# Storing the split q and k part by part: a DRAM layout with the parts as an outer dimension

## The chip, the cores and the metric

The kernel runs on one core of a Trainium2 chip. The metric is the device time of one execution in microseconds (us). TensorE, VectorE, ScalarE and GpSimd compute; SyncE issues most of the DMAs, which run on 16 DMA engines of the core. SBUF is the on-chip memory of 128 partitions (rows), PSUM the memory that TensorE writes, DRAM the memory outside.

## What is computed

One transformer block on x of shape (8, 1024, 256), float32. With 16 heads of 16 elements:

```python
x = x + attention(layernorm(x))
q, kv = xn @ Wq, xn @ Wkv                 # k and v are the same projection
q, kv = rotary(q) * 16 ** -0.5, rotary(kv)
out = softmax(q @ kv.T) @ kv              # per sequence and head
attention = out @ Wout + bout
x = x + experts(layernorm(x))             # 8 experts, each takes its top 1024 of the 8192 tokens
```

The change lies between the projection and the attention. Its output is the same.

## The kernel before

The program runs in stages, one after the other: `project`, `attend`, `finish`, then the choice of tokens and the experts. Each engine has its own instruction stream; semaphores order them. SyncE's stream is written out by hand and is strictly in order: an instruction that waits holds all behind it.

**The projection.** It walks over 64 tiles of 128 tokens, 8 tiles a sequence, two sequences a pass, as a software pipeline in which each step of a tile runs some tiles behind the one before: statistics on VectorE, centring on ScalarE (lag 5), TensorE turns the tokens (6) and multiplies with the weights (7), VectorE rotates (8), GpSimd adds (9), TensorE turns the result back (10), and at the end (11) the result is cut into two parts. ScalarE rounds it to the high part (L339, `high_done`), VectorE takes the rest as the low part (L266, `low_done`). Both go into `parts`, in SBUF [128 rows, 2 sequences, 4, 2 parts, 1024]: a row is one element of one of 8 heads, the 4 are q and k times two chunks of 8 heads. ScalarE also copies the values (L340).

When a sequence is complete, SyncE stores it (`store`, L174 to L185): four DMAs of 1 MB for the parts, each row with its two parts in one run of 8 KB, and one DMA for the values. Around these stand the loads of x for the next pass (L170), four of 512 KB per pass. `parts` has room for two sequences: before ScalarE writes the first tile of a later sequence it waits until the stores of the sequence two before it have landed (L336, L337). In ScalarE's stream the centring and the copies of later tiles stand behind this wait.

After sequence 5 SyncE issues the first loads of attention, for pairs 0 to 2 (`load_first`), and then the stores of sequences 6 and 7. `stored` (L213 to L217) waits for all stores.

**The attention.** It runs over 64 pairs of heads, in three buffers. `load` (L502) brings q and k of a pair two pairs ahead: per head 48 rows of q, the two parts and the high part again, and 48 rows of k, so that one product over 48 rows gives high x high, low x high and high x low. Per head these are four DMAs, of 128, 64, 128 and 64 KB. The 128 KB one for k (L517) reads each high row twice in a row. TensorE computes scores for the maxima (`a_sm`) ahead of the pair, VectorE reduces them, turns them into rows (L782), and SyncE sends them through DRAM into two further rows of q (L535, L542), for the first pair ScalarE does it with eight small DMAs (L531). Then TensorE computes the scores proper (`a_st`), ScalarE the exponentials, and TensorE multiplies with the values.

Three other DMAs of this stage matter below for their shapes. L606 (`a_den`) reads from DRAM four contiguous runs of 2 KB, 64 KB apart, into 128 SBUF rows of 64 B. L617 (`a_rrep`) reads four rows of 2 KB, each repeated 16 times, into 64 SBUF rows. L623 (`attended_normalised`) writes 32 SBUF rows of 2 KB to DRAM in two interleaved blocks of 16; it is issued twice per pair.

Of the kernel before, what the change touches and what calls it, by code (L numbers as in the profile page):

```python
# [16 lines left out]
F32 = mybir.dt.float32  # L17
# [9 lines left out]
B, N, D = 8, 1024, 256  # L27
H, DH = 16, 16
# [7 lines left out]
CUTS = 2  # L36
# [63 lines left out]
def project(nc, ctx, own, x, w_qkv, rot_cos, rot_sin, ident_d, parts_dram, v_dram):  # L100


    SEQS = 2
    STEP = SEQS * TILES
    PASSES = B // SEQS
# [23 lines left out]
    parts = mem.sb("p_parts", [P, SEQS, 4, CUTS, N], F32R)  # L129
# [6 lines left out]
    parts_out = [a.sem(f"p_parts_out{s}") for s in range(SEQS)]  # L136
# [28 lines left out]
    def sync(sp, load_first):  # L165
        def load(it, g):
            if past(it):

                sp.wait_ge(xc_done, it * STEP + ((g + 1) * GROUP - STEP))
            sp.dma_start(xb[:, g * GROUP:(g + 1) * GROUP],  # L170
                         x_v[bass.ds(it * GROUPS + g, 1)].rearrange("o p i d -> p (o i) d")).then_inc(x_in[g], 16)

        def store(it, s):

            done = it * STEP + (s + 1) * TILES
            sp.wait_ge(high_done, done)
            sp.wait_ge(low_done, done)
            for c in range(4):
                kind, chunk = c // 2, c % 2
                sp.dma_start(  # L180
                    parts_dram[kind, bass.ds((it * SEQS + s) * H + chunk * 8, 8)].rearrange("h d u n -> (h d) (u n)"),
                    parts[:, s, c].bitcast(F32).rearrange("p u n -> p (u n)")).then_inc(parts_out[s], 16)
            sp.wait_ge(values_done, done)
            sp.dma_start(v_dram[bass.ds(it * SEQS + s, 1)].rearrange("o r p n -> p (o r) n"),
                         values[:, s].rearrange("p r i h e -> p r (i h e)")).then_inc(v_out[s], 16)  # L185

        def body(it):

            load(it + 1, 0)
            if past(it):  # L190
                store(it - 1, 1)
            load(it + 1, 1)
            load(it + 1, 2)
            store(it, 0)
            load(it + 1, 3)

        load(0, 0)
        sp.dma_start(w[:], w_qkv.rearrange("(c p) n -> p c n", p=P)).then_inc(consts_in, 16)
        sp.dma_start(ident[:], ident_d).then_inc(consts_in, 16)
        sp.dma_start(cosb[:], rot_cos).then_inc(consts_in, 16)  # L200
        sp.dma_start(sinb[:], rot_sin).then_inc(consts_in, 16)
        for g in range(1, GROUPS):
            load(0, g)
        for it in range(PASSES - 1):
            body(it)
        store(PASSES - 2, 1)
        sp.wait_ge(parts_out[0], 16 * 4)
        sp.wait_ge(v_out[0], 16)
        load_first(sp)
        for s in range(SEQS):  # L210
            store(PASSES - 1, s)

    def stored(sp):  # L213

        for s in range(SEQS):
            sp.wait_ge(parts_out[s], 16 * 4 * PASSES)
            sp.wait_ge(v_out[s], 16 * PASSES)  # L217

    def banks_free(pe):
# [96 lines left out]
    def scalar(act):  # L316
        def centre(it, k, n):
            act.wait_ge(mv_done, n - n % GROUP + GROUP)
            if past(n, 2):

                act.wait_ge(xT_done, n - 1)
            nc.scalar.activation(xc[:, k % 2], xb[:, k], ACT.Identity, bias=mv[:, k, 0:1], scale=-1.0
                                 ).then_inc(xc_done, 1)

        def turned_tokens(it, k, n):
            act.wait_ge(xT_done, n + 1)
            if past(n, 2):

                act.wait_ge(q_done, n - 1)
            nc.scalar.copy(xcT[:, k % 2], ps_xT[:, k % 2, 0:DC]).then_inc(xcT_done, 1)  # L330

        def back(it, k, n):
            s, i = k // TILES, k % TILES
            if i == 0 and past(it):

                act.wait_ge(parts_out[s], 16 * 4 * it)  # L336
                act.wait_ge(v_out[s], 16 * it)  # L337
            act.wait_ge(rT_done, n + 1)
            nc.scalar.copy(parts[:, s, :, 0, i * P:(i + 1) * P], ps_rT[:, k % 2]).then_inc(high_done, 1)  # L339
            nc.scalar.copy(values[:, s, :, i],  # L340
                           rot[:, k % 2, D:2 * D].rearrange("p (r h d) -> p r h d", h=2, d=DH)
                           ).then_inc(values_done, 1)

        def body(j):
            for stage, lag in ((centre, CENTRE), (turned_tokens, TURN), (back, BACK)):
                n = tile(j, lag)
                if n:
                    stage(*n)

        steps(body, BACK)  # L350
# [42 lines left out]

HEAD_ROWS = 64
DATA_ROWS = 3 * DH
QK_RUNS = 2


def attend(nc, ctx, own, parts_dram, v_dram, max_dram, o_dram, rden_dram, on_dram):
# [13 lines left out]
    qb = a.sb("a_q", [P, 3, N], F32R)  # L413
    kb = a.sb("a_k", [P, 3, N], F32R)
# [22 lines left out]
    qk_in = [a.sem(f"a_qk_in{i}") for i in range(3)]  # L437
# [20 lines left out]
    drained = a.sem("a_drained")  # L458
    pv_done = a.sem("a_pv_done")
    evac_done = a.sem("a_evac_done")  # L460
    QK_LOADS = 2 * 2 * QK_RUNS

    class Pair:

# [37 lines left out]
    def load(sp, q):  # L502
        if not (q.p is not None and q.p < 3):

            sp.wait_ge(filled, (q.n - 2) * FILLS)
            sp.wait_ge(v_placed, q.n - 2)
        sp.dma_start(v_raw[:, q.buf].rearrange("p i h e -> p (i h e)"),
                     v_dram[bass.ds(q.n, 1)].rearrange("o p n -> (o p) n")).then_inc(v_in[q.buf], 16)
        for h in range(2):
            both = slice(HEAD_ROWS * h, HEAD_ROWS * h + CUTS * DH)  # L510
            third = slice(both.stop, both.stop + DH)
            q_parts, k_parts = [parts_dram[kind, bass.ds(q.n * 2 + h, 1)] for kind in range(2)]
            sp.dma_start(qb[both, q.buf, :].bitcast(F32),
                         q_parts.rearrange("o d u n -> (o d u) n")).then_inc(qk_in[q.buf], 16)
            sp.dma_start(qb[third, q.buf, :].bitcast(F32),
                         q_parts[:, :, 0].rearrange("o d n -> (o d) n")).then_inc(qk_in[q.buf], 16)
            sp.dma_start(kb[both, q.buf, :].bitcast(F32),  # L517
                         k_parts[:, :, 0].rearrange("o d n -> (o d) n").unsqueeze(1).to_broadcast([DH, CUTS, N])
                         ).then_inc(qk_in[q.buf], 16)
            sp.dma_start(kb[third, q.buf, :].bitcast(F32),  # L520
                         k_parts[:, :, 1].rearrange("o d n -> (o d) n")).then_inc(qk_in[q.buf], 16)

    def first_max_rows(eng):
        q = Pair(0, 0, 0)
# [148 lines left out]
    def tensor(pe, banks_free):  # L673
# [37 lines left out]
        def maxima(q, v, slot, h):  # L711

            qt, kc = v // 2, v % 2
            if v == 0 and h == 1:
                pe.wait_ge(qk_in[q.buf], (q.turn + 1) * 16 * QK_LOADS)
            rows = head_rows(h, DATA_ROWS)
# [1196 lines left out]

def block_kernel(nc, t, out):

    parts = nc.dram_tensor("qkv_parts", (2, B * H, DH, CUTS, N), F32).ap()
    values = nc.dram_tensor("values", (B, PAIRS, P, TILES * 2 * DH), F32).ap()
    maxima = nc.dram_tensor("turned_maxima", (NP, P, 32), F32).ap()
    o = nc.dram_tensor("attended", (NP, 2, HALVES, 2 * DH, CHUNK), F32).ap()
# [74 lines left out]
```

## Time and profile before

| what | value |
|---|---|
| median of 3 runs | 2133.21 us (2126.17 to 2133.75) |
| profiled execution | 2133.75 us, span of its instructions 2131.9 us |
| projection, by the timeline | 0 to 175 us |
| first pair's maxima and hand-over | 175 to 204 us |
| attention | 204 to about 1500 us |
| finish, choice, experts | about 1500 to 2131.9 us |

The span is the time from the first to the last instruction of the profiled execution. Busy shares are of the span; a matmul's end is modelled. A share of the DMA engines is the mean over all 16, so 0.13 can be two engines that are always busy. In the DMA view, packets are counted by size; a DMA's data packets are its contiguous runs.

### The profile page before, as it was taken

What the parts mean: (1) busy time and instruction counts of PE and PEld (TensorE: products, weight loads), DVE (VectorE), ACT (ScalarE), POOL (GpSimd) and SP (SyncE); (2) the same over time, 40 slices, a digit from 0 to 9 for tenths busy, and PEclk for the clock granted to TensorE, in tenths of its full rate; (3) what the DMA queues carried; (4) which work ended last, traced back from release to release, by engine and by line L of the source; (5) the groups of instructions that cost most, each with busy time, mean ns of one, the idle gap of its engine ahead of it and who ended that gap; (6) DMA issues with size and microseconds to landing.
All of it is one profiled execution on the core that took longest, in us unless ns stands there. A gap on an engine that the chain in (4) does not pass through costs nothing. (4 is left out here: it accounts for less than half of the span.)

```text
span 2131.9 us, 52718 instructions
## 1 busy us (share of the span) xinstructions
PE 1977.2 (93%) x16620; PEld 1028.9 (48%) x16620; DVE 1889.4 (89%) x3093; ACT 1473.5 (69%) x2778; POOL 563.2 (26%) x767
## 2 busy tenths in 40 slices
PE   7997999999999999999999999999996159999998
PEld 4553333333333333333333333333585148999997
DVE  8998899999999999999999999997487778888863
ACT  4662788888888888888888888888542034444443
POOL 4661010101101101111011011111484016555653
PEclk9996899999999999999999999999997569999999
DMA  4887232222222222222222222223493024434332
GB/s 166 311 307 231 57 89 77 86 73 82 86 69 88 79 76 86 74 81 86 69 87 81 74 88 76 78 87 123 135 336 129 24 81 93 93 83 107 85 68 28
DMA packets 163531, 225.60 MB, mean 106 GB/s; under 512 B 52115, under 2 KB 120054, under 8 KB 159350
## 3 DMA queue, kind: packets, MB, share of 16 engines
q1 hardware_dynamic: 142694, 198.86, 29.7%
q0 software_dynamic: 12288, 17.05, 4.7%
q10 hardware_dynamic: 8464, 8.67, 1.2%
q8 instruction: 40, 0.66, 0.1%
q14 instruction: 45, 0.37, 0.1%
HBM read 130.35 MB, written 94.09 MB: 105 GB/s over the span
## 5 line engine op out<-in xcount | busy, mean ns | idle before, releaser
L764 DVE TENSOR_REDUCE a_mx<-a_sm 128x2 f32<-128x1024 f32 x1024 | 1234.0, 1221 | 45.9 <-PE a_sm L717 29.6
L851 ACT ACTIVATE a_prob<-a_st 128x512 f32<-128x512 f32 x2048 | 1113.3, 597 | 198.8 <-PE a_st L686 167.0
L717 PE MATMUL a_sm<-a_k,a_q 48*128 48x512 f32 x2048 | 758.5, 459 | 10.0 <-DVE a_mx L764 8.4
L686 PE MATMUL a_st<-a_q,a_k 50*128 50x512 f32 x2048 | 759.6, 452 | 2.5 <-DMA a_q<-a_mrow 1.7
L704 PE MATMUL a_pv<-a_prob,a_v 128*32 128x256 f32 x8192 | 659.0, 394 | 23.4 <-ACT a_oraw L858 20.5
L686 PEld LDWEIGHTS a_st<-a_q,a_k 50*128 50x128 f32 x2048 | 307.9, 186 | 428.8 <-ACT a_prob L851 419.4
L704 PEld LDWEIGHTS a_pv<-a_prob,a_v 128*32 128x32 f32 x8192 | 162.0, 108 | 408.5 <-ACT a_prob L851 212.4
L717 PEld LDWEIGHTS a_sm<-a_k,a_q 48*128 48x128 f32 x2048 | 301.4, 189 | 22.1 <-DVE a_mx L764 20.1
L1766 ACT ACTIVATE e_hT<-e_ps_h,e_b1b 128x512 f32<-128x512 f32 x128 | 88.3, 690 | 208.6 <-PE e_ps_h L1803 197.8
L826 POOL TENSOR_TENSOR a_v<-a_v_raw,a_zero 128x256 f32<-128x256 f32 x64 | 39.7, 622 | 671.9 <-PE a_pv L704 671.9
L1803 PE MATMUL e_ps_o<-e_w_high,e_hT_high 128*128 128x256 f32 x512 | 146.1, 285 | 1.8 <-issue 1.4
L1803 PE MATMUL e_ps_o<-e_w_high,e_hT_low 128*128 128x256 f32 x512 | 144.8, 283 | 0.0
L1803 PE MATMUL e_ps_o<-e_w_low,e_hT_high 128*128 128x256 f32 x512 | 144.8, 283 | 0.0
L816 POOL TENSOR_TENSOR a_nsplit<-a_nm,a_zero 128x16 fp32r<-128x16 f32 x64 | 14.5, 227 | 488.6 <-DVE a_nm L772 488.6
L1656 DVE TENSOR_TENSOR e_hT_low<-e_hT,e_hT_high 128x512 fp32r<-128x512 f32 x128 | 86.6, 690 | 45.2 <-ACT e_hT_high L1772 35.7
L367 PE MATMUL p_ps_q<-p_w,p_xcT 128*128 128x512 f32 x256 | 123.0, 603 | 1.7
L1719 POOL TENSOR_TENSOR e_ahead<-l_row_no 128x1 f32<-128x1 f32 x72 | 50.2, 698 | 249.2 <-DVE e_idx L1612 158.6
L1742 POOL DMA_INDIRECT out_dram<-e_ob,e_idx x64 | 111.0, 1734 | 13.8 <-issue 8.5
L1803 PE MATMUL e_ps_h<-e_yT_high,e_w_high 128*128 128x512 f32 x256 | 101.8, 398 | 0.0
L1803 PE MATMUL e_ps_h<-e_yT_low,e_w_high 128*128 128x512 f32 x256 | 100.8, 394 | 0.0
L1803 PE MATMUL e_ps_h<-e_yT_high,e_w_low 128*128 128x512 f32 x256 | 100.8, 394 | 0.0
L1803 PEld LDWEIGHTS e_ps_o<-e_w_high,e_hT_high 128*128 128x128 f32 x512 | 98.1, 192 | 2.7 <-issue 1.6
(142 smaller groups left out, 2168.4 us busy)
## 6 DMA issues: line engine op xcount, KB each, us to landing
qkv_parts<-p_parts SPq DMA_DIRECT2D x32, 1024.0 KB, 8.2
a_q<-qkv_parts SPq DMA_DIRECT2D x128, 128.0 KB, 2.5
a_k<-qkv_parts SPq DMA_DIRECT2D x128, 128.0 KB, 2.9
attended<-a_oraw SPq DMA_DIRECT2D x64, 256.0 KB, 2.1
e_w<-in_fc_dram SPq DMA_DIRECT2D x16, 1024.0 KB, 5.4
token_table<-f_tab ACTq DMA_DIRECT2D x8, 1056.0 KB, 7.1
p_x<-in_x_dram SPq DMA_DIRECT2D x16, 512.0 KB, 6.1
values<-p_values SPq DMA_DIRECT2D x8, 1024.0 KB, 12.5
```

Source lines behind the costliest of these rows:

```text
L367: mm = nc.tensor.matmul(ps_q[:, k % 2], xcT[:, k % 2, c], w[:, c], start=(c == 0), stop=(c == DC - 1))
L686: nc.tensor.matmul(st[:, slot % RING], kb[rows, q.buf, jt * P:(jt + 1) * P], qb[rows, q.buf, ic * CHUNK:(ic + 1) * CHUNK], start=True, sto ...
L704: mm = nc.tensor.matmul(pv[row:row + 2 * DH, cols], vb[:, q.buf, jt, h, :], prob[:, jt % 2, h, start:start + QUARTER], start=(jt == 0 and ...
L717: mm = nc.tensor.matmul(sm[:, slot, h], qb[rows, q.buf, qt * P:(qt + 1) * P], kb[rows, q.buf, kc * CHUNK:(kc + 1) * CHUNK], start=True, st ...
L764: nc.vector.tensor_reduce(mx[:, qt, kc, :], sm[:, slot], AX.X, ALU.max, negate=True).then_inc(max_done, 1)
L826: nc.gpsimd.tensor_tensor(vb[:, q.buf, :, :, 0:DH], v_raw[:, q.buf], zero[:].unsqueeze(3).to_broadcast([P, TILES, 2, DH]), ALU.add).then_i ...
L851: nc.scalar.activation(prob[:, jt % 2, h, ic * CHUNK:(ic + 1) * CHUNK], st[:, slot % RING], ACT.Exp, scale=DH ** -0.5).then_inc(drained, 1)
L1656: nc.vector.tensor_tensor(group_of(hT_low, g), hT[:, g % 4], group_of(hT_high, g), ALU.subtract).then_inc(hT_low_done, 1)
L1719: nc.gpsimd.tensor_tensor(ahead[:], row_no[:], row_no[:], ALU.add).then_inc(ahead_done, 1)
L1742: nc.gpsimd.indirect_dma_start(out=out_rows, out_offset=bass.IndirectOffsetOnAxis(ap=idx[:, k, i:i + 1], axis=0), in_=ob[:, i], in_offset= ...
L1766: nc.scalar.activation(hT[:, g % 4], ps_h[:, g % 3], ACT.Gelu_apprx_tanh, bias=b1b[:, k, g % FC:g % FC + 1]).then_inc(gelu_done, 1)
L1803: return nc.tensor.matmul(to, weights, moving, start=first, stop=last)
```

## The change

The DRAM tensor of the parts changes its layout from (kind, head, element, part, token) to (head, kind, part, element, token). Each store of a row's two parts becomes two stores of one part. The loads take runs of rows that are contiguous in DRAM: for q 16 rows of part 0, 16 of part 1, then part 0 again, where the first 32 rows had the two parts alternating; for k 16 rows of part 0, then parts 0 and 1, where it was part 0 with each row twice, then part 1. The order of the 48 rows of q and of k changes with it, and the sum over them stays the same. The counts in the waits follow.

```diff
--- before.py
+++ after.py
@@ -177,9 +177,10 @@
             sp.wait_ge(low_done, done)
             for c in range(4):
                 kind, chunk = c // 2, c % 2
-                sp.dma_start(
-                    parts_dram[kind, bass.ds((it * SEQS + s) * H + chunk * 8, 8)].rearrange("h d u n -> (h d) (u n)"),
-                    parts[:, s, c].bitcast(F32).rearrange("p u n -> p (u n)")).then_inc(parts_out[s], 16)
+                for part in range(CUTS):
+                    sp.dma_start(
+                        parts_dram[bass.ds((it * SEQS + s) * H + chunk * 8, 8), kind, part],
+                        parts[:, s, c, part].bitcast(F32)).then_inc(parts_out[s], 16)
             sp.wait_ge(values_done, done)
             sp.dma_start(v_dram[bass.ds(it * SEQS + s, 1)].rearrange("o r p n -> p (o r) n"),
                          values[:, s].rearrange("p r i h e -> p r (i h e)")).then_inc(v_out[s], 16)
@@ -204,7 +205,7 @@
         for it in range(PASSES - 1):
             body(it)
         store(PASSES - 2, 1)
-        sp.wait_ge(parts_out[0], 16 * 4)
+        sp.wait_ge(parts_out[0], 16 * 4 * CUTS)
         sp.wait_ge(v_out[0], 16)
         load_first(sp)
         for s in range(SEQS):
@@ -213,7 +214,7 @@
     def stored(sp):
 
         for s in range(SEQS):
-            sp.wait_ge(parts_out[s], 16 * 4 * PASSES)
+            sp.wait_ge(parts_out[s], 16 * 4 * CUTS * PASSES)
             sp.wait_ge(v_out[s], 16 * PASSES)
 
     def banks_free(pe):
@@ -333,7 +334,7 @@
             s, i = k // TILES, k % TILES
             if i == 0 and past(it):
 
-                act.wait_ge(parts_out[s], 16 * 4 * it)
+                act.wait_ge(parts_out[s], 16 * 4 * CUTS * it)
                 act.wait_ge(v_out[s], 16 * it)
             act.wait_ge(rT_done, n + 1)
             nc.scalar.copy(parts[:, s, :, 0, i * P:(i + 1) * P], ps_rT[:, k % 2]).then_inc(high_done, 1)
@@ -393,7 +394,8 @@
 
 HEAD_ROWS = 64
 DATA_ROWS = 3 * DH
-QK_RUNS = 2
+Q_RUNS = ((0, 0, 2), (2 * DH, 0, 1))
+K_RUNS = ((0, 0, 1), (DH, 0, 2))
 
 
 def attend(nc, ctx, own, parts_dram, v_dram, max_dram, o_dram, rden_dram, on_dram):
@@ -458,7 +460,7 @@
     drained = a.sem("a_drained")
     pv_done = a.sem("a_pv_done")
     evac_done = a.sem("a_evac_done")
-    QK_LOADS = 2 * 2 * QK_RUNS
+    QK_LOADS = 2 * (len(Q_RUNS) + len(K_RUNS))
 
     class Pair:
 
@@ -507,18 +509,12 @@
         sp.dma_start(v_raw[:, q.buf].rearrange("p i h e -> p (i h e)"),
                      v_dram[bass.ds(q.n, 1)].rearrange("o p n -> (o p) n")).then_inc(v_in[q.buf], 16)
         for h in range(2):
-            both = slice(HEAD_ROWS * h, HEAD_ROWS * h + CUTS * DH)
-            third = slice(both.stop, both.stop + DH)
-            q_parts, k_parts = [parts_dram[kind, bass.ds(q.n * 2 + h, 1)] for kind in range(2)]
-            sp.dma_start(qb[both, q.buf, :].bitcast(F32),
-                         q_parts.rearrange("o d u n -> (o d u) n")).then_inc(qk_in[q.buf], 16)
-            sp.dma_start(qb[third, q.buf, :].bitcast(F32),
-                         q_parts[:, :, 0].rearrange("o d n -> (o d) n")).then_inc(qk_in[q.buf], 16)
-            sp.dma_start(kb[both, q.buf, :].bitcast(F32),
-                         k_parts[:, :, 0].rearrange("o d n -> (o d) n").unsqueeze(1).to_broadcast([DH, CUTS, N])
-                         ).then_inc(qk_in[q.buf], 16)
-            sp.dma_start(kb[third, q.buf, :].bitcast(F32),
-                         k_parts[:, :, 1].rearrange("o d n -> (o d) n")).then_inc(qk_in[q.buf], 16)
+            for kind, (buf, runs) in enumerate(((qb, Q_RUNS), (kb, K_RUNS))):
+                for row, part, parts in runs:
+                    row += HEAD_ROWS * h
+                    sp.dma_start(buf[row:row + parts * DH, q.buf, :].bitcast(F32),
+                                 parts_dram[bass.ds(q.n * 2 + h, 1), kind, part:part + parts]
+                                 .rearrange("o s d n -> (o s d) n")).then_inc(qk_in[q.buf], 16)
 
     def first_max_rows(eng):
         q = Pair(0, 0, 0)
@@ -1913,7 +1909,7 @@
 
 def block_kernel(nc, t, out):
 
-    parts = nc.dram_tensor("qkv_parts", (2, B * H, DH, CUTS, N), F32).ap()
+    parts = nc.dram_tensor("qkv_parts", (B * H, 2, CUTS, DH, N), F32).ap()
     values = nc.dram_tensor("values", (B, PAIRS, P, TILES * 2 * DH), F32).ap()
     maxima = nc.dram_tensor("turned_maxima", (NP, P, 32), F32).ap()
     o = nc.dram_tensor("attended", (NP, 2, HALVES, 2 * DH, CHUNK), F32).ap()
```

## Rows read from the trace of the kernel before

**Rows 1.** The page, parts 1 and 2 (DMA: busy tenths in 40 slices).
```profile
span 2131.9 us, 52718 instructions
...
PE 1977.2 (93%) x16620; PEld 1028.9 (48%) x16620; DVE 1889.4 (89%) x3093; ACT 1473.5 (69%) x2778; POOL 563.2 (26%) x767
...
DMA  4887232222222222222222222223493024434332
```

**Rows 2.** Windows: stretch, length, busy per engine, TensorE clock, DMA share, GB/s.
```profile
43.00:52.00 9.00, 8.87 (x39) 5.17 (x38) 8.96 (x22) 5.51 (x15) 5.62 (x6) 1.00 1.01 412
61.50:81.20 19.70, 19.43 (x81) 11.00 (x80) 19.61 (x51) 12.45 (x33) 12.51 (x12) 1.00 0.88 321
165.00:170.00 5.00, 4.60 (x20) 2.35 (x18) 4.53 (x10) 2.50 (x8) 2.54 (x2) 1.00 1.03 167
170.00:175.00 5.00, 1.74 (x8) 1.13 (x8) 3.35 (x7) 2.57 (x6) 4.24 (x5) 0.73 1.03 399
204.00:222.00 18.00, 17.90 (x94) 6.57 (x96) 10.89 (x10) 9.67 (x18) 0.46 (x2) 0.50 0.00 1
262.70:263.80 1.10, 1.10 (x14) 0.46 (x12) 1.08 (x2) 0.93 (x2) 0.00 (x0) 1.00 0.22 88
323.50:324.50 1.00, 1.00 (x14) 0.38 (x12) 0.98 (x2) 0.84 (x2) 0.00 (x0) 1.00 0.13 49
```

**Rows 3.** DMA view, one beat, 61.5 to 81.2 us (last number: us to landing).
```profile
DMA packets 2674, 6.32 MB, mean 321 GB/s; under 512 B 112, under 2 KB 2160, under 8 KB 2160
...
values<-p_values SPq DMA_DIRECT2D x1, 1024.0 KB, 13.0
```

**Rows 4.** Timeline of SyncE's queue, 0 to 330 us: start, length, line.
```profile
41.76 3.11 SPq L180 DMA_DIRECT2D qkv_parts<-p_parts  x4
44.91 1.26 SPq L184 DMA_DIRECT2D values<-p_values  x1
...
140.42 3.60 SPq L180 DMA_DIRECT2D qkv_parts<-p_parts  x4
```

**Rows 5.** Waits, 41.7 to 175 us: total, times, longest; the first rows.
```profile
ACT p_parts L339 <- PE p_ps_rT L376: 50.5, 55, 1.4
POOL p_rot L302 <- ACT p_values L340: 45.8, 39, 1.3
```

**Rows 6.** Waits, 300 to 1450 us, of all engines and of SyncE's queue.
```profile
PEld a_st L686 <- ACT a_prob L851: 373.9, 908, 0.4
...
SPq L535 <- DVE a_mrow L782: 236.9, 57, 4.3
```

**Rows 7.** Instructions on tensor qkv_parts: ns min/median/max, first and last start.
```profile
L513 SPq DMA_DIRECT2D a_q<-qkv_parts x128: 315/342/1227, 150.6 to 1453.0; - x128
...
L517 SPq DMA_DIRECT2D a_k<-qkv_parts x128: 565/601/1280, 153.1 to 1454.0; - x128
```

**Rows 8.** DMA view, 329.9 to 331.0 us, the DMA of L606.
```profile
DMA packets 136, 0.02 MB, mean 15 GB/s; under 512 B 132, under 2 KB 132, under 8 KB 136
```

**Rows 9.** DMA view, 262 to 264.6 us, the DMA of L617.
```profile
DMA packets 68, 0.13 MB, mean 50 GB/s; under 512 B 4, under 2 KB 4, under 8 KB 68
```

**Rows 10.** Timelines of TensorE, VectorE and ScalarE, in order of time.
```profile
12.28 3.48 PE L367 MATMUL p_ps_q<-p_w,p_xcT 128*128 128x512 f32 x4
...
15.81 1.88 PE L367 MATMUL p_ps_q<-p_w,p_xcT 128*128 128x512 f32 x4
...
174.36 0.69 DVE L266 TENSOR_TENSOR p_parts<-p_ps_rT,p_parts 128x512 fp32r<-128x512 f32 x1 [0.82 <-ACT p_parts L339]
...
197.08 5.84 ACTq L531 DMA_DIRECT2D a_q<-a_mrow  x8
...
204.10 0.76 PE L686 MATMUL a_st<-a_q,a_k 50*128 50x512 f32 x1 [1.71 <-DMA a_q<-a_mrow]
...
222.13 0.20 DVE L782 STREAM_TRANSPOSE a_mrow<-a_nsplit 128x32 f32<-128x32 f32 x1
```

**Rows 11.** Line L217, SyncE's wait for all stores and values.
```profile
L217 SPq EVENT_SEMAPHORE  x1: 27/27/27, 197.8 to 197.8; - x1
```

## Prediction

> **What bounds the kernel now.** I read the page first [rows 1]: TensorE is busy 93% and VectorE 89% of 2131.9 us, the DMA engines little, except in the first four slices. Those slices are the projection stage, the only one that writes the tensor whose layout changes; so I cut it out with the windows [rows 2], the DMA view [rows 3] and SyncE's timeline [rows 4]. The reader is to see three things.
>
> First, the stage keeps a beat of 19.7 us per sequence: the first store is issued at 41.76, the sixth at 140.42, five beats of 19.73 [rows 4], with VectorE busy 19.61 of 19.70 us [rows 2]. No ScalarE wait on a store stands among the waits of this stage [rows 5].
>
> Second, the DMA engines are already the next limit: 6.32 MB a beat, their share 0.88 [rows 2, 3]. A burst of stores alone runs at 412 GB/s with all 16 busy [rows 2], 25.75 GB/s for each.
>
> Third, the attention stage (204 to about 1500 us) is held by the engines: the largest wait before a matmul there is for ScalarE, none is for a load of q or k, and SyncE itself waits 236.9 us in 57 times for the turned maxima [rows 6]. In 1150 us that is one pair per 20.2 us.
>
> **The change, part by part.**
>
> *The loads.* Each of the 64 pairs still issues eight q/k DMAs with the same bytes and the same 4 KB runs. Two of them lose the repeated source (L517, 601 ns to issue); written like L513 they cost 342 ns [rows 7]. That is 2 x 0.26 = 0.5 us of SyncE per pair, after which it waits 4 us for VectorE anyway [rows 6]: nothing. Without that cover it would be 33 us over the kernel, in either direction. Which rows of the 128 receive what changes nothing that TensorE reads: 48 rows as before, with the products in another order.
>
> *The stores.* 4 DMAs of 1 MB per sequence become 8 of 512 KB. SBUF side: 128 rows of 4 KB. DRAM side: 8 heads, 256 KB apart, each 64 KB in one piece. The bytes are the same. What counts is how many of the 16 engines such a DMA gets. The trace shows it for other shapes:
> - 128 rows on both sides: 7 DMAs of one beat leave 112 packets below 512 B [rows 3], which are completion marks, 16 per DMA. So 16 engines.
> - L606, 128 rows of 64 B in SBUF, but on the DRAM side four blocks of one contiguous 2 KB run each: 132 small packets, 128 of data and 4 marks [rows 8] (four more are larger and belong to the next DMA). So 4 engines.
> - L617, on the DRAM side four rows, each read 16 times, 64 rows in SBUF: 64 packets and 4 marks [rows 9]; 88 GB/s at a share of 0.22, 3.5 of 16 [rows 2], so 4 engines.
> - L623, two blocks: two of these DMAs are outstanding together at 323.5 to 324.5 us, and the share is 0.13, 49 GB/s [rows 2]. Two engines, and both DMAs on the same two.
>
> The number of engines follows the outermost DRAM blocks. L606 is the nearest: contiguous inner run, 128 SBUF rows. With eight blocks I take 8 engines, 8 x 25.75 = 206 GB/s, and the same eight for each store, as L623 shows. (The Trainium skill, DMA: Bandwidth & Descriptors, section "Why a DMA increments its semaphore by 16 and not by 1", says that a DMA is spread over the largest number up to 16 that divides the slowest dimension of both sides; by that rule 128 and 8 give 8. The trace agrees with its 2, 4 and 16 engines. By that rule the sum is the one below; with the old 16 it is zero.)
>
> *What a beat then costs on those eight engines.* Parts: 4 x 1.049 MB = 4.19 MB, at 412 GB/s 10.2 us now, at 206 GB/s 20.4 us. Values and x keep 16 engines: 0.88 x 19.7 - 10.2 = 7.1 us. Together 27.5 us against a beat of 19.7 us. The projection becomes bound by eight DMA engines.
>
> *Where it stalls.* The parts buffer holds two sequences. ScalarE (L336) may write sequence s+2 only when the stores of s have landed. Behind that wait in ScalarE's queue stand the centring and the turned tokens of later tiles, so TensorE and VectorE stop too. Let D be when a sequence is complete and L when its stores have landed. Now the values land 13.0 us after an issue that is 3.15 us behind the first store [rows 3, 4]: 16.1 us = 10.2 + 3.5 (values, half of the 7.1) + 2.4 of latency. After: L0 = 41.8 + 20.4 + 3.5 + 2.4 = 68.1, while sequence 2 wants its buffer at 61.5. From there the eight engines never run dry (D(s+2) = L(s) + 19.7 is 8 us before the engines get to it), so each L is 27.5 after the last; one x load fewer behind sequence 4 takes off 1.8: L5 = 68.1 + 5 x 27.5 - 1.8 = 203.8. Sequence 7 then needs what it needs now, from 160.1 (140.4 + 19.7) to 175.05 [rows 10]: 15.0 us. D7 = 218.8, that is +43.7.
>
> *The clock.* TensorE now runs from about 15 us at the upper level (2.4 GHz, granted 1.00) and is still there from 165 to 170; in 170 to 175 it is busy 1.74 us of 5 and the mean falls to 0.73, on its way to 0.50 (1.2 GHz) [rows 2]. The change puts a gap of 7 to 8 us (27.5 - 19.7) before each sequence from the third on, so it will drop there. The same four matmuls take 3.48 us at the lower level and 1.88 at the upper [rows 10]; a tile of 2.4 us becomes 4.7. The 8 us of slack above hide that in the middle. In sequence 7 nothing hides it: one tile, +2.3 us. Bounds: 0, and, since 204 to 222 us show TensorE full and still at 0.50 [rows 2], a sequence with 26 us of it, +12.
>
> *The hand-over to attention.* Pair 0 lands about 5 us after 203.8, ahead of D7. ScalarE's eight small DMAs at 197.08 take until 204.10, where TensorE waits 1.7 us for them [rows 10]. Now the stores end at 197.8 [rows 11]; after, store 7 is still on the low engines. Lower bound 0, upper 4 (eight DMAs of 8 rows an engine, each row behind one 4 KB packet of 0.16 us, is 11 instead of 7 us): I take 2. SyncE's wait for all stores ends at 197.8 now, 24 us before pair 1's maxima are turned at 222.13 [rows 10, 11] and SyncE, which stands in that wait, must send them on. After: 203.8, then 2.75 MB of first loads at 167 GB/s [rows 2], 16.5 us, then 2 x 23.9 and 2.4, 270 us, against 222 + 48 = 270. TensorE asks for them seven of sixteen steps later, 8.8 us. It fits: nothing.
>
> **Sum:** 43.7 + 2.3 + 2 = +48 us. The profiled execution has span 2131.9 and time 2133.75, against a median of 2133.2: 2181 us, +2.3%.
>
> **Rivals.**
> - *Sixteen engines after all* (0.10): a head's 64 KB is one contiguous piece and could be cut into 128 equal rows. Then only four more issues of 0.78 us (3.11 for four [rows 4]) on SyncE per sequence, 3.1 of a beat of 19.7: 2133 us. Against it: L606.
> - *Eight engines, partly hidden* (0.07): if the eight are not always the same ones, or if x and values wait less than the 7.1 us, the beat shrinks towards 20.4 + 2.4 and the price to 15 to 25 us: 2153. Against it: L623.
> - *Eight engines that get in each other's way* (0.06): from 165 to 170 us the engines are full at only 167 GB/s, on transfers that touch 16 or 32 SBUF rows [rows 2], a rate of 0.41. If the new stores fell to half rate, parts cost 40.8 us a beat, L5 = 88.5 + 5 x 47.9 = 328 and the time about 2300. For the price to exist the eight heads' rows must collide; L617's four blocks of 16 rows do not (22 GB/s or more each). (The Trainium skill, SBUF — State Buffer, section "Door 1: The DMA port swizzle", puts rows 32 apart on one port of memory; by that, heads 0 and 2 share ports and may halve each other. No row here of eight engines shows it.)
> - *Faster* (0.02): the contiguous loads shorten the first loads (165 to 170 us, the DMA engines full [rows 2]) so that sequence 6 is stored earlier, and the beat of attention gains from SyncE's 0.5 us a pair. It decides only if TensorE waited for q or k anywhere; it would be 1% at most, 2112 us. No wait row supports it.
>
> **How the numbers follow.** Likeliest (0.75): 2181, own range 2160 to 2205 (beat on the eight engines 25 to 29 us, clock 0 to 12, hand-over 0 to 4). Leaving out the 0.10 and 0.02 below and the 0.06 above, and adding room on both sides for the partly hidden case and a longer lower-clock stretch: 2150 to 2220. A kernel like this can be told from no change at about 0.5%, 11 us. Faster 0.02; within 0.5% 0.11; slower 0.87.
>
> **What would show it.** Store DMAs with half the completion marks (8); DMA share near 0.6 to 0.7 in the projection though the stage is waiting; ScalarE waits at L339 on a store, about 7 us, once per sequence from the third; stores issued 27 us apart; the granted clock dipping; VectorE's first maximum at about 221 us instead of 176, and from there on the same spacing as before. Wrong if the stores still show 16 marks, or if the wait is there and the stage's beat is other than 25 to 29 us.

## The result and the profile after

The changed kernel takes 2191.49 us (median of 4 runs, 2186.74 to 2195.25) against 2129.69 us before: a ratio of 1.0312, with a 95% interval of 1.0274 to 1.035. It is slower by 62 us, inside the range and 10 us above the forecast. The profiled execution took 2197.37 us, its span is 2195.6 us, 63.7 above that of before.

The page of the changed kernel, its first two parts and the packets of the DMA part:

```profile
span 2195.6 us, 52636 instructions
...
PE 1989.7 (91%) x16620; PEld 1034.6 (47%) x16620; DVE 1892.5 (86%) x3093; ACT 1471.8 (67%) x2778; POOL 562.9 (26%) x767
...
DMA  3667623233323323322332332333486033343432
...
DMA packets 167627, 225.60 MB, mean 103 GB/s; under 512 B 52115, under 2 KB 120054, under 8 KB 167542
```

Against [rows 1] the busy times hardly moved: VectorE had 1889.4 us, TensorE 1977.2. The first four digits of the DMA line fell from 4887 to 3667 though the stage moves the same bytes, and the last stores now reach into a fifth slice. The number of packets below 512 B answers the main question. The same line of the page before is:

```profile
DMA packets 163531, 225.60 MB, mean 106 GB/s; under 512 B 52115, under 2 KB 120054, under 8 KB 159350
```

It was 52115 before, and it is 52115 now, with 64 stores where there were 32. 32 stores with 16 completion marks are 512 small packets, and so are 64 stores with 8. So each new store runs on 8 engines.

The windows, with the columns of [rows 2]; the first two are the burst of stores of sequence 0, then a whole beat, then the hand-over to attention:

```profile
43.00:45.00 2.00, 1.87 (x10) 1.13 (x9) 2.00 (x6) 1.32 (x4) 1.92 (x4) 1.00 0.48 84
50.00:54.00 4.00, 3.86 (x19) 2.26 (x18) 3.96 (x14) 2.37 (x7) 2.82 (x4) 1.00 0.51 209
95.00:122.20 27.20, 21.68 (x80) 12.24 (x80) 20.17 (x50) 12.37 (x32) 12.50 (x12) 0.87 0.67 229
...
246.50:266.00 19.50, 3.95 (x10) 1.42 (x10) 6.81 (x7) 0.00 (x0) 0.00 (x0) 0.50 0.53 172
```

A share of 0.51 at 209 GB/s stands where [rows 2] have 1.01 at 412: half the engines, each at its full rate. The reader should also see the first row. In the first two microseconds the share is nearly the same, 0.48, but only 84 GB/s are moved.

SyncE's timeline, against [rows 4]:

```profile
41.77 12.15 SPq L181 DMA_DIRECT2D qkv_parts<-p_parts  x8
...
67.95 11.42 SPq L181 DMA_DIRECT2D qkv_parts<-p_parts  x8
...
95.11 11.07 SPq L181 DMA_DIRECT2D qkv_parts<-p_parts  x8
...
176.40 12.97 SPq L181 DMA_DIRECT2D qkv_parts<-p_parts  x8
...
218.77 10.90 SPq L181 DMA_DIRECT2D qkv_parts<-p_parts  x8
...
231.67 29.64 SPq L181 DMA_DIRECT2D qkv_parts<-p_parts  x8
...
284.61 0.36 SPq L531 DMA_DIRECT2D turned_maxima<-a_mrow  x1
```

Stores were issued 19.7 us apart; they are now 26.2 us apart at first and 26.7 to 27.6 after. SyncE itself is held: the eight stores of sequence 7 take it 29.64 us to issue. That fits a backlog on the eight engines: the parts of sequences 6 and 7 are 8.4 MB, 40 us at 209 GB/s. The waits of all engines in the projection, against [rows 5], where ScalarE waited for TensorE alone:

```profile
POOL p_rot L303 <- ACT p_values L341: 88.4, 34, 11.8
ACT p_parts L340 <- PE p_ps_rT L377: 50.2, 41, 3.3
ACT p_parts L340 <- DMA values<-p_values: 48.9, 6, 11.5
PEld p_ps_xT L359 <- ACT p_xc L323: 39.5, 6, 9.9
PE p_ps_xT L359 <- ACT p_xc L323: 38.1, 6, 9.7
```

ScalarE waits six times for the stores of two sequences before, once for each sequence from the third on, 48.9 us in all. The row names the DMA of the values, since SyncE issues it behind the parts and it lands last. TensorE then waits for ScalarE's centring (38.1 us), which stands behind that wait in ScalarE's queue. Single instructions from the timelines of ScalarE, VectorE and TensorE, against [rows 10]:

```profile
71.69 0.58 ACT L340 CAST p_parts<-p_ps_rT 128x512 fp32r<-128x512 f32 x1 [11.47 <-DMA values<-p_values]
...
98.40 0.58 ACT L340 CAST p_parts<-p_ps_rT 128x512 fp32r<-128x512 f32 x1 [6.92 <-DMA values<-p_values]
...
208.65 0.58 ACT L340 CAST p_parts<-p_ps_rT 128x512 fp32r<-128x512 f32 x1 [5.19 <-DMA values<-p_values]
...
223.86 0.69 DVE L267 TENSOR_TENSOR p_parts<-p_ps_rT,p_parts 128x512 fp32r<-128x512 f32 x1 [0.36 <-ACT p_parts L340]
...
246.58 11.50 ACTq L527 DMA_DIRECT2D a_q<-a_mrow  x8
...
266.29 0.76 PE L682 MATMUL a_st<-a_q,a_k 50*128 50x512 f32 x1 [14.39 <-DMA a_q<-a_mrow]
...
284.32 0.20 DVE L778 STREAM_TRANSPOSE a_mrow<-a_nsplit 128x32 f32<-128x32 f32 x1
```

And SyncE's wait for all stores, against [rows 11]:

```profile
L218 SPq EVENT_SEMAPHORE  x1: 28/28/28, 280.2 to 280.2; - x1
```

From these rows the 63.7 us between the two profiled executions can be laid out without a rest. VectorE finishes the last tile at 224.55 us instead of 175.05: **+49.5 in the projection**. From there to TensorE's first scores for attention it took 29.05 us and takes 41.74: **+12.7 in the hand-over**, where ScalarE's eight small DMAs need 19.7 us (246.58 to 266.29) instead of 7.0. From the first scores to the end it took 1927.8 us and takes 1929.3: **+1.5 in all the rest**, with all 64 pairs and their changed loads in it. (Experiment 10 shows how uncertain this last figure is.) The loads themselves became quicker to issue, as forecast; L517 in [rows 7] took 601 ns:

```profile
L515 SPq DMA_DIRECT2D a_k<-qkv_parts x256: 315/348/847, 205.6 to 1516.5; - x128
```

### The profile page after: what moved, and what is told of

Its sections match the earlier page's. It is cut to its first block and busy times, and to the rows that moved or that the text cites. A ratio compares the mean times of both kernels' runs of the same rounds, so it can differ in the third digit from the quotient of the medians.

```text
span 2195.6 us, 52636 instructions
## 1 busy us (share of the span) xinstructions
PE 1989.7 (91%) x16620; PEld 1034.6 (47%) x16620; DVE 1892.5 (86%) x3093; ACT 1471.8 (67%) x2778; POOL 562.9 (26%) x767
## 2 busy tenths in 40 slices
DMA packets 167627, 225.60 MB, mean 103 GB/s; under 512 B 52115, under 2 KB 120054, under 8 KB 167542
## 5 line engine op out<-in xcount | busy, mean ns | idle before, releaser
L682 PE MATMUL a_st<-a_q,a_k 50*128 50x512 f32 x2048 | 759.4, 452 | 15.5 <-DMA a_q<-a_mrow 14.4
L812 POOL TENSOR_TENSOR a_nsplit<-a_nm,a_zero 128x16 fp32r<-128x16 f32 x64 | 14.4, 226 | 501.6 <-DVE a_nm L768 501.6
L368 PE MATMUL p_ps_q<-p_w,p_xcT 128*128 128x512 f32 x256 | 133.2, 646 | 0.3
L340 ACT CAST p_parts<-p_ps_rT 128x512 fp32r<-128x512 f32 x64 | 37.5, 586 | 108.5 <-PE p_ps_rT L377 59.5
L303 POOL TENSOR_TENSOR p_rot<-p_tcos,p_tsin 128x512 f32<-128x512 f32 x64 | 81.4, 1273 | 111.1 <-ACT p_values L341 93.9
```

The source lines that it names most:

```text
L303: nc.gpsimd.tensor_tensor(rot[:, k % 2], t_cos[:, k % 2], t_sin[:, k % 2], ALU.add).then_inc(rot_done, 1)
L368: mm = nc.tensor.matmul(ps_q[:, k % 2], xcT[:, k % 2, c], w[:, c], start=(c == 0), stop=(c == DC - 1))
L682: nc.tensor.matmul(st[:, slot % RING], kb[rows, q.buf, jt * P:(jt + 1) * P], qb[rows, q.buf, ic * CHUNK:(ic + 1) * CHUNK], start=True, sto ...
```

## The experiments

Each ratio below is against the kernel before on the same chip, with its 95% interval.

**1. pad8: the blocks alone.** The kernel before, with one unused row behind each head in DRAM. Stores keep their number, size and 8 KB runs, and the loads are the old ones.

```diff
-    parts = nc.dram_tensor("qkv_parts", (2, B * H, DH, CUTS, N), F32).ap()
+    parts = nc.dram_tensor("qkv_parts", (2, B * H, DH + 1, CUTS, N), F32).ap()[:, :, 0:DH]
...
-                    parts_dram[kind, bass.ds((it * SEQS + s) * H + chunk * 8, 8)].rearrange("h d u n -> (h d) (u n)"),
+                    parts_dram[kind, bass.ds((it * SEQS + s) * H + chunk * 8, 8)].rearrange("h d u n -> h d (u n)"),
```

> The kernel before with one unused row of 8 KB behind each head in DRAM, so that the four 1 MB stores of a sequence keep their runs of 8 KB, their number and their loads, but their DRAM side falls into 8 blocks. Theory (the outermost blocks set the number of engines): 8 marks per store, 206 GB/s, stores issued 26 to 28 us apart, the first maximum of attention near 226 us, and the whole of the loss: 55 to 65 us above the kernel before. Rivals (the loss comes from twice as many DMAs of half the size, from 4 KB runs, from the 256 KB distance of the heads, or from the changed loads): within 5 us of the kernel before.

Measured: 2190.65 us, ratio 1.0308 (1.0269 to 1.0347). The packets, and two windows of the first burst:

```profile
DMA packets 163275, 225.60 MB, mean 103 GB/s; under 512 B 51859, under 2 KB 119798, under 8 KB 159094
```

```profile
43.00:45.00 2.00, 1.87 (x9) 1.05 (x8) 2.00 (x5) 1.56 (x4) 1.92 (x4) 1.00 0.51 106
58.00:62.00 4.00, 4.00 (x19) 2.37 (x18) 3.96 (x14) 1.56 (x4) 1.64 (x2) 1.00 0.51 213
```

51859 is 256 less than before: 32 stores, each with 8 marks fewer. The share is 0.51 at 213 GB/s. The loss is the whole loss of the change, so neither the number nor the size of the stores, nor their runs, nor the distance of 256 KB, nor the loads are needed for it. ScalarE waits six times, 45.5 us. The parts of the loss are not quite the same: the last tile is finished 45.2 us later than before and the hand-over takes 18.8 us more (the change: 49.5 and 12.7).

**2. pad4: the dose.** The same with the unused row behind every second head, so that 4 blocks remain.

```diff
-    parts = nc.dram_tensor("qkv_parts", (2, B * H, DH, CUTS, N), F32).ap()
+    parts = nc.dram_tensor("qkv_parts", (2, B * PAIRS, 2 * DH + 1, CUTS, N), F32).ap()[:, :, 0:2 * DH]
...
-                    parts_dram[kind, bass.ds((it * SEQS + s) * H + chunk * 8, 8)].rearrange("h d u n -> (h d) (u n)"),
+                    parts_dram[kind, bass.ds((it * SEQS + s) * PAIRS + chunk * 4, 4)].rearrange("h d u n -> h d (u n)"),
...
-            q_parts, k_parts = [parts_dram[kind, bass.ds(q.n * 2 + h, 1)] for kind in range(2)]
+            q_parts, k_parts = [parts_dram[kind, bass.ds(q.n, 1), h * DH:(h + 1) * DH] for kind in range(2)]
```

> The kernel before with the unused row behind every second head: the stores keep size, number and 8 KB runs, and their DRAM side falls into 4 blocks. Theory (one engine for each outermost block): 4 marks per store, a burst at 103 GB/s, parts 40.8 us a sequence, stores issued 45 to 49 us apart, the first maximum near 330 us and the time 2285 to 2320 us. Rival (irregular stores share some fixed loss): the same 60 us as with 8 blocks.

Measured: 2332.67 us in two runs, ratio 1.096 (1.088 to 1.104).

```profile
DMA packets 163147, 225.60 MB, mean 97 GB/s; under 512 B 51731, under 2 KB 119670, under 8 KB 158966
```

```profile
46.00:58.00 12.00, 11.87 (x51) 6.80 (x50) 11.96 (x30) 7.80 (x20) 7.05 (x8) 1.00 0.25 96
```

```profile
PE a_st L686 <- DMA a_q<-turned_maxima: 15.5, 1, 15.5
```

384 small packets fewer, 12 per store: 4 marks each, and a share of 0.25. The stores are issued 45.2 and 45.5 us apart at first, as expected; the time is 13 us above the expected range. The projection came out as expected (the first maximum at 334.5 us); what was carried too low lies behind it. The hand-over takes 12.0 us more than in the kernel before, and the rest after the first scores 33.6 us more: SyncE stands in its wait for all stores until 418.3 us, pair 1's maxima, turned at 392.54, go out only then, and TensorE waits 15.5 us for them. With 16, 8 and 4 engines for the stores the kernel loses 0, 61 and 204 us.

**3. part_major: eight stores of 512 KB on 16 engines.** The parts are stored one by one in runs of 4 KB, as in the change, but the parts are the outermost dimension of the layout, so a store is 128 regular rows. The loads keep the old order of rows.

```diff
-    parts = nc.dram_tensor("qkv_parts", (2, B * H, DH, CUTS, N), F32).ap()
+    parts = nc.dram_tensor("qkv_parts", (2, CUTS, B * H, DH, N), F32).ap()
...
+                for part in range(CUTS):
+                    sp.dma_start(
+                        parts_dram[kind, part, bass.ds((it * SEQS + s) * H + chunk * 8, 8)].rearrange("h d n -> (h d) n"),
+                        parts[:, s, c, part].bitcast(F32)).then_inc(parts_out[s], 16)
```

> The parts are stored part by part, eight DMAs of 512 KB per sequence in runs of 4 KB, but into a layout with the parts outermost, so that each store is 128 regular rows on both sides; the loads keep their rows in the old order. Theory: 16 marks per store, beat 19.7 us, within 5 us of the kernel before. Rival (number, size and runs of the stores cost): the beat grows beyond 19.7 us, +10 us and more.

Measured: 2128.43 us, ratio 1.0006 (0.9979 to 1.0034).

```profile
DMA packets 168139, 225.60 MB, mean 106 GB/s; under 512 B 52627, under 2 KB 120566, under 8 KB 168054
```

```profile
43.00:52.00 9.00, 8.87 (x39) 5.18 (x38) 8.96 (x23) 5.53 (x15) 5.60 (x6) 1.00 1.02 405
```

512 small packets more: 64 stores with 16 marks. The burst runs at 405 GB/s, and there is no wait on a store. Twice as many stores, half as large, cost nothing.

**4. per_head: the change's layout and loads, on 16 engines.** Each store moves one head with both parts, 16 rows.

```diff
-                for part in range(CUTS):
-                    sp.dma_start(
-                        parts_dram[bass.ds((it * SEQS + s) * H + chunk * 8, 8), kind, part],
-                        parts[:, s, c, part].bitcast(F32)).then_inc(parts_out[s], 16)
+                for h in range(8):
+                    sp.dma_start(
+                        parts_dram[bass.ds((it * SEQS + s) * H + chunk * 8 + h, 1), kind]
+                        .rearrange("o u d n -> (o d) u n"),
+                        parts[h * DH:(h + 1) * DH, s, c].bitcast(F32)).then_inc(parts_out[s], 16)
```

> The changed kernel with its layout and its loads as they are, but each store moves one head with both parts: 16 rows on both sides outermost, 128 KB, 32 DMAs per sequence instead of 8. Theory: 16 engines each, so the DMA share of the projection returns; what is left is SyncE's issue time, 32 x 0.4 to 0.78 us, 13 to 25 us a sequence, against a beat of 19.7: between 2130 and 2160 us, and attention's pairs as far apart as before. Rival (the new layout or the new loads cost by themselves): still 50 us or more above the kernel before.

Measured: 2166.04 us, ratio 1.0183 (1.0152 to 1.0214), a little above the expected range. The reason is not only SyncE:

```profile
43.00:52.00 9.00, 8.87 (x37) 4.93 (x36) 8.96 (x24) 6.13 (x16) 5.38 (x7) 1.00 0.90 222
```

The engines are busy at 0.90 and yet move 222 GB/s. So the number of engines came back and the rate did not. The next two kernels leave out the new layout and loads.

**5 and 6. rows32 and rows16: few rows per store in the old layout.** The kernel before, each 1 MB store cut into four of 32 SBUF rows (rows32) or eight of 16 (rows16), contiguous in DRAM, with the old loads.

```diff
+                for g in range(4):
+                    sp.dma_start(
+                        parts_dram[kind, bass.ds((it * SEQS + s) * H + chunk * 8 + g * 2, 2)]
+                        .rearrange("h d u n -> (h d) (u n)"),
+                        parts[g * 2 * DH:(g + 1) * 2 * DH, s, c].bitcast(F32)
+                        .rearrange("p u n -> p (u n)")).then_inc(parts_out[s], 16)
```

This is rows32; rows16 has `range(8)` and one head in place of two.

> The kernel before with its layout and loads, each 1 MB store cut into four of 256 KB that take 32 SBUF rows each. 16 engines and 8 KB runs as before, 16 issues per sequence at 0.5 to 0.8 us, 8 to 13 us of SyncE. Theory A (stores of few neighbouring rows run slower at the same number of busy engines): the engines are busy near 1.0 at 200 to 300 GB/s in a burst, and the beat may grow a little, 0 to 20 us in all. Theory B (the per-head kernel lost only to SyncE's issues): bursts at 400 GB/s and no change of time.

> The kernel before with its layout and loads, each 1 MB store cut into eight of 128 KB, one head of 16 SBUF rows each, 32 issues per sequence. It has the store shape of the per-head kernel without its layout and loads. If shape and issue alone cost there, it loses the same 30 to 40 us; if the layout or the loads have a part, it loses less.

Measured: rows32 2142.09 us, ratio 1.0069 (1.0037 to 1.010); rows16 2153.09 us, ratio 1.0124 (1.0068 to 1.0179). The same window of each and one that leaves out the start of the burst, rows32 first:

```profile
43.00:52.00 9.00, 8.88 (x38) 4.89 (x37) 8.96 (x25) 5.67 (x16) 6.01 (x6) 1.00 0.90 231
46.00:57.00 11.00, 10.87 (x46) 6.08 (x45) 10.96 (x28) 6.60 (x18) 7.39 (x8) 1.00 0.90 264
```

```profile
43.00:52.00 9.00, 8.87 (x38) 5.04 (x37) 8.96 (x25) 5.88 (x16) 5.38 (x7) 1.00 0.93 222
46.00:57.00 11.00, 10.88 (x46) 6.15 (x44) 10.96 (x28) 7.32 (x19) 6.28 (x7) 1.00 0.92 218
```

The issues of the stores (ns: shortest/median/longest), rows32 and rows16, and SyncE's timeline of rows16:

```profile
L181 SPq DMA_DIRECT2D qkv_parts<-p_parts x128: 332/990/1895, 42.9 to 216.4; - x128
```

```profile
L181 SPq DMA_DIRECT2D qkv_parts<-p_parts x256: 314/547/1965, 41.4 to 239.7; - x128
```

```profile
60.62 2.24 SPq L170 DMA_DIRECT2D p_x<-in_x_dram  x2
62.95 20.84 SPq L181 DMA_DIRECT2D qkv_parts<-p_parts  x32
83.84 0.74 SPq L187 DMA_DIRECT2D values<-p_values  x1
```

For rows32 theory A holds. Its burst moves 264 GB/s with the engines busy at 0.90, against 412 for the 1 MB stores of 128 rows, and the stores hold SyncE back: an issue takes 990 ns in the median where the shortest takes 332. SyncE needs 15 us of a beat of 20 for the 16 stores. (In the window from 43 us the 231 GB/s include the start of the burst.) For rows16 and per_head the two theories are not separated. They move 218 to 222 GB/s, but there SyncE's own stream is full: the 32 stores, the values and the loads of x stand back to back for about 24 us, an issue takes 547 ns in the median, and a store lands 2.9 us after its issue where the quickest lands in 2.5, so hardly any waits behind others. The edits also change two things at once, the rows of a store and its size; which of them lowers the rate was not tried. (The Trainium skill, SBUF — State Buffer, "Door 1: The DMA port swizzle", gives 32 rows 8 of 16 memory ports, and 16 rows 4. As an estimate from that page, half and a quarter of 412 GB/s would be 206 and 103 GB/s; the runs move more, 264 and 218. Several of these stores, on different rows, are in flight at a time, so neither run tests a single one.) rows16 loses 25 us and per_head 37; their intervals overlap. Whether the new layout and loads have a part in these 12 us is left open; in the changed kernel everything after the first scores came to +1.5 us.

**7. late7: the small DMAs of the first pair go first.** The changed kernel, SyncE holds sequence 7's stores until ScalarE's eight small DMAs have landed.

```diff
-        for s in range(SEQS):
-            store(PASSES - 1, s)
+        store(PASSES - 1, 0)
+        first_rows_in(sp)
+        store(PASSES - 1, 1)
...
+    load_first.rows_in = lambda sp: sp.wait_ge(first_m_in, 16 * 2 * BLOCKS)
```

> The changed kernel, but SyncE holds the last sequence's stores until ScalarE's eight small DMAs (the maxima rows of the first pair) have landed. Theory (these rows queue behind the stores on the shared low engines): the small DMAs take about 7 to 10 us instead of 19.7, TensorE's wait for them falls from 14.4 us to 2 to 4, the kernel gains 10 to 12 us against the changed one; the stores of sequence 7 land at about 280 us, and pair 1's maxima go out at once or up to 7 us late, without a wait of TensorE. Rival (they are slow for another cause, such as ScalarE's own issue): no gain, or a loss since the last store ends later.

Measured: 2196.61 us, ratio 1.035 (1.0297 to 1.0404). Two waits of TensorE, 200 to 340 us:

```profile
PE a_st L685 <- DMA a_q<-turned_maxima: 4.8, 1, 4.8
...
PE a_st L685 <- DMA a_q<-a_mrow: 1.7, 1, 1.7
```

The wait for the first pair's rows fell from 14.4 to 1.7 us, as the theory said, and the first scores start at 253 instead of 266 us. The time did not follow. The stores now end at 284.5 us, SyncE is in its wait for them, and pair 1's rows go out 13 us after VectorE turned them. TensorE stops for 4.8 us, and the granted clock falls again and stays at the lower level (1.2 GHz) for some 30 us, though TensorE is busy all the time:

```profile
289.00:319.00 30.00, 29.78 (x167) 9.92 (x168) 16.52 (x16) 15.46 (x29) 1.08 (x3) 0.50 0.22 52
```

**8. late7_free: and the wait for all stores moved back.** As late7, with `stored(sp)` behind pair 1's rows in SyncE's queue.

```diff
-            if q.first():
-                stored(sp)
-            elif q.plus(2).exists():
+            if not q.first() and q.plus(2).exists():
                 load(sp, q.plus(2))
...
+            if q.first():
+                stored(sp)
```

> The changed kernel with the last sequence's stores held until the first pair's small DMAs have landed, as before, and in addition SyncE's wait for all stores moved behind pair 1's maxima rows. Theory (two things at the hand-over stand in the stores' backlog, the first pair's rows and, through SyncE's order, pair 1's rows): TensorE waits 1.7 us for the first and not at all for the second, the clock rises once and stays, and the kernel gains 10 to 15 us against the changed one: 2176 to 2182 us. Rival (the 12 us come back elsewhere in any case): within 4 us of the changed kernel.

Measured: 2192.22 us, ratio 1.031 (1.0251 to 1.037). No gain beside the changed kernel's 1.0312. SyncE's timeline:

```profile
255.07 11.90 SPq L181 DMA_DIRECT2D qkv_parts<-p_parts  x8
...
273.45 7.37 SPq L532 DMA_DIRECT2D turned_maxima<-a_mrow  x1
286.41 1.39 SPq L539 DMA_DIRECT2D a_q<-turned_maxima  x2
```

Pair 1's maxima are issued at 273.45 us, at once, but the issue takes 7.37 us, and the read that follows can go only at 286.41: the write was issued behind sequence 7's stores, which were still being moved. TensorE waits 8.0 us.

**9. spread7: the last stores in three portions.** The changed kernel, sequence 7's stores issued behind the maxima rows of pairs 1, 2 and 3, three, three and two of them; SyncE waits for all stores at pair 3.

```diff
+            if q.p is not None and q.p < 3:
+                stored.last_store(sp, q.p)          # three, three, two and the values
+            elif q.p == 3:
+                stored(sp)
```

> The changed kernel, with the stores of sequence 7 taken out of the hand-over altogether: three of the eight are issued after pair 1's maxima rows, three one pair later, the last two and the values another pair later, and SyncE waits for all stores at pair 3. Theory (the hand-over's extra cost is the stores' backlog in the rings that the maxima rows of pairs 0 and 1 also use, and late7 and late7_free only moved it from one to the other): TensorE waits 1.7 us for pair 0's rows and not for pair 1's, the clock rises once, and 10 to 14 us come back against the changed kernel: 2176 to 2182 us; the projection keeps its loss of about 49 us. Rival (the 12 us come back elsewhere whatever is done): within 4 us of the changed kernel.

Measured: 2193.47 us, ratio 1.031 (1.0292 to 1.0329). Waits of TensorE, 200 to 400 us:

```profile
PE a_sm L731 <- DMA a_k<-qkv_parts: 4.2, 1, 4.2
...
PE a_st L700 <- DMA a_q<-a_mrow: 1.7, 1, 1.7
```

The hand-over is smooth now, pair 1's rows go out at 274.31 us, ten earlier than in the changed kernel, and then a load of k for pair 4 comes late, issued behind the second portion of stores (at 300.45 us) and landing only when TensorE has stopped for 4.2 us; the maxima of pairs 3 and 4 are turned 25.3 and 25.4 us after the ones before where 20.3 is the beat, and the clock falls once more. The theory named the right backlog and was wrong that spreading it dodges it: the rival holds.

**10. changed_again.** The changed kernel unchanged, on the chip of experiment 9.

> The changed kernel as it is, beside the others on the same chip: 2185 to 2197 us.

Measured: 2183.84 us, ratio 1.028 (1.0253 to 1.0306). Beside spread7 this is 9.6 us less, so spreading did not help, though the two intervals just overlap. All executions of the changed kernel, here and behind the result, lie between 2183 and 2210 us. Its trace shows where much of this comes from. The first scores start at 266.35 us, as in the change's first trace, but the clock is back at the upper level 17 us sooner. Two windows, of the first trace and of this one:

```profile
266.00:292.00 26.00, 25.71 (x136) 9.22 (x140) 15.15 (x15) 13.64 (x26) 0.46 (x2) 0.50 0.25 81
```

```profile
276.00:292.00 16.00, 16.00 (x158) 5.93 (x156) 15.55 (x15) 14.15 (x27) 0.70 (x3) 1.00 0.14 37
```

Why the same program gets the clock at 275 us in one execution and at 292 in another, with TensorE nearly always busy from 266 us on in both, no run shows. The traces side by side, in us:

| kernel | last tile done | hand-over | first scores to end | span |
|---|---|---|---|---|
| before | 175.05 | 29.05 | 1927.8 | 2131.9 |
| changed | 224.55 | 41.74 | 1929.3 | 2195.6 |
| changed_again | 225.21 | 41.14 | 1914.9 | 2181.2 |
| late7 | 224.33 | 29.05 | 1941.7 | 2195.1 |
| late7_free | 226.15 | 29.05 | 1931.0 | 2186.2 |
| spread7 | 227.00 | 29.05 | 1933.6 | 2189.6 |

So the +49.5 and the +12.7 come out the same twice, while the stretch behind them differs by 14 us between two executions of one kernel. The +1.5 us of the first pair of traces is therefore no measurement of the loads to a microsecond; it says that attention did not change by more than such differences.

## Why the prediction was right, and where it was not

- **The number of engines** (the likeliest case, eight engines): right, shown by the marks of the change and of experiments 1 to 3. The rival of sixteen engines is out, and so is "partly hidden": the two DMAs of L623 had shown the same engines taken twice, and the share stays near 0.5 whenever only stores run. The Trainium skill's rule (DMA: Bandwidth & Descriptors, "Why a DMA increments its semaphore by 16 and not by 1"), the largest number up to 16 that divides the slowest dimension of both sides, gives 16, 8 and 4 engines here; the marks agree in every case.
- **The beat** of 27.5 us: 26.7 to 27.6 us measured between the issues of the stores from the second on. ScalarE gets its buffer first at 71.69 and last at 208.65 us, where 68.1 and 203.8 were computed. From one buffer to the next it is 27.4 us in the mean (25.2 to 30.4). Of the 4.9 us, 3.6 arise in the first burst, which starts at 84 GB/s with a share of 0.48. By an estimate from the windows, 84 and then 113 GB/s for 2 us each where 209 follow, the slow start costs 2.1 of them. A rate per busy engine of less than half is what the rival "in each other's way" described, but for some 4 us only; in full flow the rate is 209 GB/s. Whether its reason, rows that collide, is also the reason here, no run shows. A rival can be true in kind and small in size.
- **The clock**: right that it drops in the gaps (mean 0.87 over 95 to 122.2 us), that this hides in the slack, and too high in what sequence 7 pays: from 208.65 to 224.55 it took 15.9 us, 0.9 more than the 15.0 before, where 2.3 had been added. The clock's mean over this stretch is 0.88, against 0.91 before. The projection came to +49.5 against 46.0, which is 4.9 too little for the buffers and 1.4 too much here.
- **The hand-over**: this step failed in size. "I take 2", with 4 as the upper bound; it is 12.7. The bound let each of the 64 rows on an engine wait for one 4 KB packet of 0.16 us, 11 us in all. The eight DMAs took 19.7, so 0.31 us for each row; and ScalarE's own issue went from 5.84 to 11.50 us. That they wait for the stores is shown by late7, which brought them back to 7.0 us (issued at 246.35, first scores at 253.37) and their issue to 5.84; why a row costs twice one packet is not.
- **SyncE's wait for all stores** was put at 270 us and ended at 280.2, 4 us ahead of pair 1's turn at 284.32. The stores of sequences 6 and 7 took 61.4 us from the first issue at 218.77, where 2 x 23.9 + 2.4 were computed. It just fitted, only because the hand-over was late as well: luck, since both steps were put too low. late7 and pad4 show the price when it does not.
- **The loads and attention**: no change was forecast and none shows: +1.5 us from the first scores to the end, within the 14 us by which two executions of the changed kernel differ there, and 348 ns for the issue of L517's successor.
- **Sum**: 48 forecast, 61.8 by the medians and 63.7 between the profiled executions: 10.7 of the difference is the hand-over, 3.5 the projection, 1.5 the rest.

What experiments 7 to 9 add: each of the three took the hand-over back to 29.05 us, as in the kernel before, and none made the kernel faster. In late7 sequence 7's stores take 31 us, from 253.25 to 284.5. Whatever stands behind them is late, be it pair 0's rows, pair 1's rows or pair 4's k, and in each of the three TensorE's stop brought the clock to the lower level once more. Whether another order could mend it was not tried.

## What to carry to other kernels

Before changing a DRAM layout, write down the outermost dimension of both sides of every DMA that touches it. In this kernel 128 rows at equal distances counted as 128, and 8 groups of rows with a gap behind each counted as 8. It decided how many DMA engines worked, and a layout that suits the loads can halve the stores. Count completion marks in the trace to check. When a transfer is slow at the end of a stage, moving it in the order may only choose who waits, as in all three attempts here. And before a difference of some 10 us in a late stage is explained, look at when the clock rose.

## What the runs showed of the hardware

- Marks per DMA are 16, 8 and 4 for 128, 8 and 4 outermost blocks, at 412, 209 and 96 GB/s; with several such stores outstanding the share stays at 0.51 and 0.25, so they did not spread over different engines.
- Stores of 32 neighbouring SBUF rows and 256 KB keep 16 engines busy at 0.90 and move 264 GB/s; those of 16 rows and 128 KB 218 GB/s at 0.92, there with SyncE's stream full. The share alone looks like a saturated kernel; only with GB/s beside it does one see that each engine moves little more than half, or two thirds, of what it can.
- Stores on eight engines that start on empty queues run at 84 to 113 GB/s for about 4 us and then at 209, without any change in the program; with 8 KB runs it is much the same (106 at first, then 213), on four engines too (53 from 43 to 45 us, later 106), and in late7 again (61 to 119 GB/s from 254 to 258 us, then 208). On sixteen engines it does not happen: 414 GB/s from 43 to 45 us in the kernel before.
- A DMA issue can hold its engine for long while earlier stores are being moved: 29.64 us for eight stores of 512 KB, 7.37 us for one DMA of 16 KB.
